# Reordering weight requests and small VectorE work at the start of a fused layer-norm, scan and ternary feed-forward kernel

## The diff under test

Wb and Wc are requested once X's second piece has landed instead of its third, and beta is requested behind them instead of ahead. Beta's sums for the gate, and the gate's bias, move on VectorE from between the two halves of the second norm to behind the first low part of z. W2's scale moves behind the decay scan of the second half of the channels. Three products whose result nobody reads are added on TensorE behind the turn of the first half of z.

```diff
--- before.py
+++ after.py
@@ -259,11 +259,11 @@
                 sp.dma_start(tile_rows(0, i * n, n).rearrange("p (s d) -> p s d", d=D),
                              x_rows[:, 0, i * n:(i + 1) * n, :]).then_inc(piece_loaded[i], 16)
             sp.dma_start(w_proj[:, 0:KB, :], Wa.rearrange("(k p) d -> p k d", p=P)).then_inc(proj_loaded[0], 16)
-            sp.wait_ge(piece_loaded[PIECES - 2], 16)
-            sp.dma_start(beta_rows[:], beta.rearrange("(a d) -> a d", a=1).broadcast_to([P, D])).then_inc(beta_loaded, 16)
+            sp.wait_ge(piece_loaded[PIECES - 3], 16)
             for i, w in ((1, Wb), (2, Wc)):
                 sp.dma_start(w_proj[:, i * KB:(i + 1) * KB, :],
                              w.rearrange("(k p) d -> p k d", p=P)).then_inc(proj_loaded[i], 16)
+            sp.dma_start(beta_rows[:], beta.rearrange("(a d) -> a d", a=1).broadcast_to([P, D])).then_inc(beta_loaded, 16)
             sp.dma_start(w1_rows.rearrange("p (f d) -> p f d", d=D),
                          W1.rearrange("(f p) d -> p f d", p=P)).then_inc(w1_loaded, 16)
             for k in range(KB):
@@ -642,6 +642,7 @@
             keep_warm(7)
             pe.wait_ge(zn_done, HSUBS)
             turn_half(0, zn, slot[2], z_turned)
+            keep_warm(3)
             pe.wait_ge(gamma_ready, 1)
             turn_weights(turned_rest, 1, 3)
             pe.wait_ge(zn_done, SUBS)
@@ -964,14 +965,14 @@
                 if h == 0:
                     dve.wait_ge(par_turned, 1)
                     nc.vector.tensor_copy(par[:], slot[1][:, 0:NPAR]).then_inc(par_ready, 1)
-                    dve.wait_ge(beta_loaded, 16)
-                    sum_beta(0, KB)
-            low_weights(turned_first, 0, KB, 0)
+                    low_weights(turned_first, 0, KB, 0)
             dve.wait_ge(par_ready, 1)
-            bias_of_gate()
             nc.vector.tensor_scalar(par_scaled[:], par[:, PROJ_BIAS:STATE0 + KB], PROJ_SCALE, None,
                                     ALU.mult).then_inc(par_scaled_made, 1)
             low_first(0, z_hi[0], z_lo[0], slot[2], z_hi_first, z_lo_first)
+            dve.wait_ge(beta_loaded, 16)
+            sum_beta(0, KB)
+            bias_of_gate()
             sum_beta(KB, NPROJ)
             low_first(1, z_hi[0], z_lo[0], slot[3], z_hi_first, z_lo_first)
             low_weights(turned_rest, KB, NPROJ, KB)
@@ -979,8 +980,8 @@
             place_zero(0)
             decay(0, 0)
             low_first(0, x_hi, x_lo, x_turn_slot[0], x_hi_first, x_lo_first)
+            decay(0, 1)
             scale(1, slot[0][:, HALF:HALF + 1])
-            decay(0, 1)
             low_first(1, x_hi, x_lo, x_turn_slot[1], x_hi_first, x_lo_first)
             biases_scaled()
             statistics(1)
```

## What the kernel has to compute

```python
x = X                                   # (4, 1024, 256)
xn = layernorm(x)
# branch 1: gated scan
Z = layernorm(xn) * gamma + beta
A = sigmoid(Z @ Wa.T + ba);  P = cumprod(A, axis=1)
S = cumsum((Z @ Wb.T + bb) / (P + 1e-8), axis=1)
attn = (Z @ Wc.T + bc) * (P * (h0 + S)) + xn
# branch 2: feed-forward with ternary weights
scale = max(mean(abs(W)), 1e-8);  tern(W) = clip(round(W / scale), -1, 1)
ffn = gelu(xn @ tern(W1).T + b1) @ tern(W2).T + b2      # exact gelu
out = x + attn + ffn
```

## The kernel as it stood

| | |
|---|---|
| measured time | 202.99 us (202.95 to 203.33) |
| profiled execution, its own time | 202.76 us |
| its span | 201.0 us |
| PE busy | 193.5 us (96%) |
| DVE busy | 134.1 us (67%) |
| ACT busy | 138.7 us (69%) |
| POOL busy | 136.9 us (68%) |
| granted TensorE clock | 1.00 |

### One profiled run, no edit

The page is one execution under the profiler, slowest core; times in us unless marked ns, Lnnn a source line. Parts: engine busy times, 40 slices in busy tenths (PEclk is TensorE's granted clock), DMA queues, the critical chain, the costliest instruction groups (busy, mean ns, idle before and its releaser), DMA issues.

```text
span 201.0 us, 3122 instructions
## 1 busy us (share of the span) xinstructions
PE 193.5 (96%) x1205; PEld 119.2 (59%) x1205; DVE 134.1 (67%) x198; ACT 138.7 (69%) x134; POOL 136.9 (68%) x129
## 2 busy tenths in 40 slices
PE   5789999999999999999999999999999999999994
PEld 4566533447659644444799644444799644446994
DVE  3998899999999665989993665785352235190023
ACT  2168999996497989929938489929977147729100
POOL 1667999999998999875989635656970045646600
PEclk9999999999999999999999999999999999999999
DMA  4697369505559605054601405055602300000014
GB/s 150 208 381 257 82 168 211 195 17 99 100 104 108 204 5 104 3 104 91 115 8 64 145 3 104 4 101 94 118 0 74 134 3 0 0 0 0 3 66 143
DMA packets 40101, 18.94 MB, mean 94 GB/s; under 512 B 29700, under 2 KB 39832, under 8 KB 40088
## 3 DMA queue, kind: packets, MB, share of 16 engines
q1 hardware_dynamic: 40048, 18.75, 37.4%
q10 hardware_dynamic: 40, 0.01, 0.0%
HBM read 7.22 MB, written 4.19 MB: 57 GB/s over the span
## 4 chain that ended last, share of the span: by engine, by line
PE 82%; ACT 9%; DMA 4%; issue 1%; SPq 1%; ACTq 0%; DVE 0%
PE slot L712 26%; PE slot L607 26%; PE slot L698 22%; PE slot L705 3%; ACT gelu L544 3%; PE slot L621 3%; DMA rows<-in_L_attn_X_dram 2%; DMA gelu<-in_L_attn_Wc_dram 2%; ACT g_hi L523 1%; ACT keep L490 1%; ACT g_lo L460 1%; ACT keep L502 1%; PE slot L591 1%; ACT L544 1%; ACT L490 1%
## 5 line engine op out<-in xcount | busy, mean ns | idle before, releaser
L405 POOL TENSOR_TENSOR g_lo<-gelu,g_hi 128x1024 f16<-128x1024 f32 x29 | 65.4, 2274 | 39.9 <-ACT g_hi L523 39.9
L544 ACT ACTIVATE gelu<-slot,par 128x1024 f32<-128x1024 f32 x32 | 35.6, 1113 | 27.5 <-PE slot L698 27.5
L698 PE MATMUL slot<-x_hi,w1T 128*128 128x512 f16 x128 | 37.9, 379 | 0.3 <-DVE keep L912 0.2
L698 PE MATMUL slot<-x_lo,w1T 128*128 128x512 f16 x128 | 37.9, 379 | 0.0
L712 PE MATMUL slot<-w2T,g_lo 128*128 128x256 f16 x256 | 33.2, 273 | 0.0
L523 ACT CAST g_hi<-gelu 128x1024 f16<-128x1024 f32 x32 | 32.8, 1041 | 0.0
L712 PE MATMUL slot<-w2T,g_hi 128*128 128x256 f16 x256 | 28.9, 273 | 0.3 <-ACT g_hi L523 0.3
L952 DVE TENSOR_TENSOR rows<-slot,rows 128x512 f32<-128x512 f32 x15 | 10.2, 690 | 27.7 <-PE slot L705 26.2
L712 PEld LDWEIGHTS slot<-w2T,g_hi 128*128 128x128 f16 x256 | 24.9, 98 | 4.5 <-ACT g_hi L523 0.8
L712 PEld LDWEIGHTS slot<-w2T,g_lo 128*128 128x128 f16 x256 | 25.0, 98 | 2.8
L607 PE MATMUL slot<-z_hi,w_hi 128*128 128x512 f16 x88 | 22.6, 379 | 0.4 <-issue 0.3
(11 more groups left out here) (96 smaller groups left out, 255.2 us busy)
## 6 DMA issues: line engine op xcount, KB each, us to landing
out_dram<-rows SPq DMA_DIRECT2D x15, 256.0 KB, 2.1
rows<-in_L_attn_X_dram SPq DMA_DIRECT2D x3, 1024.0 KB, 5.8
rows<-in_L_attn_X_dram SPq DMA_DIRECT2D x4, 256.0 KB, 3.8
g_hi<-in_L_ffn_W_dram SPq DMA_DIRECT2D x1, 1024.0 KB, 6.8
gate<-in_L_ffn_W_dram SPq DMA_DIRECT2D x2, 512.0 KB, 7.9
gelu<-in_L_attn_Wa_dram SPq DMA_DIRECT2D x1, 256.0 KB, 4.7
gelu<-in_L_attn_Wb_dram SPq DMA_DIRECT2D x1, 256.0 KB, 4.2
gelu<-in_L_attn_Wc_dram SPq DMA_DIRECT2D x1, 256.0 KB, 4.4
```

The costliest lines, as they stand in the source:

```text
L405: nc.gpsimd.tensor_tensor(g_lo[:, f, :], gelu[:, f % G_BUFFERS, :], g_hi[:, f, :], ALU.subtract).then_inc(g_lo_done, 1)
L544: nc.scalar.activation(gelu[:, f % G_BUFFERS, :], slot[f % 2][:], ACT.Gelu, bias=par[:, B1 + f:B1 + f + 1], scale=1.0 / ROW_SCALE).then_in ...
L698: mm = nc.tensor.matmul(dst[:, c], w1T[:, f, k, :], (x_hi, x_lo)[n][:, half_subs(half), k, :], start=(k == 0 and n == 0), stop=(k == KB - ...
```

## On the chip

Slower: a run takes 1.3% more time than it did.

The changed kernel takes 205.73 us (median of 5, 205.44 to 205.99) against 202.99 us before on the same chip: ratio 1.0129, 95% interval 1.0118 to 1.0141. It is 2.7 us slower, where 0.5 us had been forecast.

A forecast was written before the change was run, and what follows sets the result against it. TensorE, busy nearly throughout, was to carry to the end the delay of the first tile's second read product, its 0.3 us early win not counting: 202.99 + 0.5 = 203.5 us, range 202.9 to 203.9.

The forecast's parts named there:

- Beta's sums make W1's scale 0.5 to 0.7 us late: On VectorE, behind z's low part: the moved sums cost their whole 0.7 to 0.9 us, delaying W1's scale 0.5 to 0.7.
- the hole that the sums leave: VectorE, 9.88 to 10.58, before the norm's roots end at 10.32: beta's sums cost only 0.2 us there.
- The delay goes by rounding, keep, term and second norm to the read product: From W1's scale through GpSimd's rounding and first keep: term, norm and read product start about 0.5 us later.
- The weights' wait is removed and about 0.3 us is won, off the path: TensorE up to 17 us: 0.60 us wait for Wc removed, half given back; the win does not set the end.
- VectorE's 0.9 us from taking the decay first leads only to a wait for keep, and TensorE carries the delay to the end without a further pause: VectorE gains 0.9 us before W2's scale but waits for keep; TensorE carries about 0.5 us from the read product on.

## Review

### Why the prediction was wrong

**The main cause.** The change is 2.7 us slower because GpSimd's two low gelus of the first tile come ahead of VectorE's three, instead of behind them, near 49 us, where each engine blocks the other. (A low gelu is the fp16 low part of one 128x1024 block of the feed-forward's gelu.) With nothing but that order forced in the kernel before, the kernel took 205.81 us (ratio 1.0138; the change has 1.0129). With the opposite order assured in the changed kernel by one more wait, it took 203.31 us on a chip where the changed kernel took 204.96 and the kernel before 202.85 (ratio 1.0011, interval 0.9993 to 1.0029). The size of 2.7 us is in part luck: all five executions of the first measurement took over 205.4 us, as those with the loss do, but only three of six of the same kernel in the second. Without the loss the change costs little: with that wait on two chips, and with W2's scale put back, the medians were 203.2 to 203.3 us, at most 0.5 us above the kernel before.

**The trigger.** It is the part of the change that moves W2's scale behind the second decay scan. Moved alone in the kernel before, it gave 205.06 to 205.99 us in eight of ten executions; taken out of the changed kernel, all ten executions were at 202.91 to 203.75 us. VectorE then ends the moments of the next tile 0.70 us sooner (32.44 instead of 33.14), ahead of GpSimd's first keep. GpSimd's roots no longer wait 0.17 us for them, while VectorE's own row still waits for keep. GpSimd so arrives 0.2 us sooner relative to VectorE: the low part of z starts 3.3 us behind GpSimd's norms of x instead of 3.1. In the changed kernel's profile only one more of these norms, of 0.54 us each when undisturbed, has still to begin when the low part of z starts, where two had before; GpSimd's next instruction behind it is a low gelu of 2.1 us. In the profiles with the loss the norm gets in as soon as the low part of z ends, and both low gelus follow at once; in those of the moved scale without the loss VectorE's first low gelu comes ahead of the norm. That step from the 0.2 us to the lost turn is read from the profiles, not tested by itself.

**Beta's sums make W1's scale 0.5 to 0.7 us late: too large for the profiled execution, right in others.** W1's scale came 0.29 us late. The forecast overlooked that the diff also moves the low weights into the hole that the sums leave (they run at 10.06, while VectorE waits for the roots), so the hole is not lost. Of the 0.29 us, 0.26 were already there in this profile before the sums, since the statistics of X's second half started at 6.43 instead of 6.17. That start lies between 5.8 and 7.1 us in all the profiles, with the old requests as with the new ones, so it can't be charged to the requests either. Counted from the start of the second half of z's norm, which takes that start out, W1's scale came 7.72 to 7.74 us later in the five profiles with the sums in their old place; with the new one it came 7.73, 7.75, 8.01, 8.20, 8.22 and 8.22 us later. So the move cost about 0.5 us in three of six, and nothing in the profile of the result.

**The delay goes by rounding, keep, term and second norm to the read product: right.** Keep was 0.31 us late, the term 0.31, and the second read product of the first tile started at 42.18 us instead of 41.87, at the end of a wait for that norm.

**The weights' wait is removed and about 0.3 us is won, off the path: right in kind.** The wait of 0.60 us for Wc is gone, the first gate product started 0.12 us sooner, and at the turn of x (18.71 against 18.64) the win was spent. With the requests moved alone the median was about 1 us above that of the kernel before, so they have a cost besides, which the forecast lacked and which stays open.

**VectorE's 0.9 us from taking the decay first leads only to a wait for keep, and TensorE carries the delay to the end without a further pause: this is the step that failed.** The 0.9 us did end in a wait of 1.06 us for keep on VectorE. But the moments in front of that wait release GpSimd, and that was not followed: the forecast put at nothing what the two engines then do to each other. TensorE did pause again, ahead of 54.5, 69.0 and 94.7 us, and its delay grew from 0.31 to 0.67, 1.25 and 2.80 us. The first step is the low part of z, 0.38 us longer behind a norm of GpSimd; it comes ahead of the low gelus. The last step is the largest. VectorE came out of the stretch at 49 us 3 us late, GpSimd's roots of tile 2 with it (67.75 instead of 64.80), and so GpSimd had five low gelus to run back to back from 79.8 on; the low part of z that TensorE needs next took 7.82 us among them instead of 3.97.

**What stays open.** Which of the engines gets the turn at 49 us differs between executions of one kernel: with W2's scale moved alone two of ten were without the loss, and with the whole change but the old requests seven of ten. What decides it within the 0.2 us was not tried, nor why the changed kernel has the loss less often with the old requests. Nor is it settled why the requests moved alone gave six of ten executions at 204.2 to 205.1 us.

### What to carry to other kernels

Where two engines block each other, an instruction that gets done sooner is not free even if its own engine then only waits: list what it releases on the other engine, and look at the next stretch that both contend for. A chain of turns that fell well by chance is worth a semaphore: the added wait of GpSimd cost it 2.4 us of idle time, and none of twenty executions was above 203.8 us. And read the spread of single executions before a median, since here one kernel gave 202.5 and 206.0 us on the same chip.

### What the runs showed of the hardware

Time in which VectorE or GpSimd is blocked by the other stands in these traces as part of the instruction's own duration, without a gap: a norm of GpSimd of 0.54 us took 3.65 us from 46.65 in the kernel before, and VectorE's low gelu of 1.2 us took 5.8 us from 49.43 in the changed one.

Who is next when both engines have an instruction ready is not a fixed rule here. In the executions with the loss VectorE did not get in between two low gelus of GpSimd (two SBUF inputs, 2.1 us each) that stood ready: its own first one ended only behind both, and its low part of z, 2.3 us alone, took 7.82 us from 82.55 and ended only behind the fourth of five. In other executions one low gelu of GpSimd came between VectorE's second and third, and the three took 5.70 us.

One turn lost was nearly made up, two in a row were not: in the profiles the roots of tile 2 started at 64.80 us in the kernel before, at 65.33 in the changed kernel with the requests put back, where one turn was lost, and at 67.75 in the changed kernel, where two were.
